# A key tile's block of sums in two parts of 256 queries, one behind each score pair

**Trace summary.** The page is one execution under the profiler, slowest core; times in us unless marked ns, Lnnn a source line. Parts: engine busy times, 40 slices in busy tenths (PEclk is TensorE's granted clock), DMA queues, the critical chain, the costliest instruction groups (busy, mean ns, idle before and its releaser), DMA issues. The chain is left out here.

```text
span 3693.8 us, 52030 instructions
## 1 busy us (share of the span) xinstructions
PE 3455.4 (94%) x20194; PEld 1500.0 (41%) x20194; DVE 2933.3 (79%) x3204; ACT 2450.6 (66%) x4472; POOL 244.4 (7%) x440
## 2 busy tenths in 40 slices
PE   8579999999999999999999999999999799999999
PEld 3223333333333333333333333333332278888887
DVE  6599999999999999999999999999997045555554
ACT  2108888888888888888888888888888622222222
POOL 3200000000000000000000000000000011111100
PEclk8759999999999999999999999999999899999999
DMA  8910000000000010001000100000000231111100
GB/s 208 218 26 13 12 14 11 24 13 13 13 24 21 11 58 14 13 11 60 11 13 17 28 13 13 13 13 13 12 9 4 59 146 42 35 36 36 36 18 12
DMA packets 64088, 125.10 MB, mean 34 GB/s; under 512 B 13447, under 2 KB 25800, under 8 KB 62648
## 3 DMA queue, kind: packets, MB, share of 16 engines
q1 hardware_dynamic: 54920, 102.49, 10.0%
q0 software_dynamic: 8928, 19.35, 1.9%
HBM read 90.59 MB, written 41.16 MB: 36 GB/s over the span
## 5 line engine op out<-in xcount | busy, mean ns | idle before, releaser
L697 DVE TENSOR_REDUCE group_max<-wide 128x2 f32<-128x1024 f32 x2048 | 2408.8, 1219 | 231.2 <-PE wide L521 226.7
L668 ACT ACTIVATE probs<-scores 128x512 f32<-128x512 f32 x4046 | 2202.0, 600 | 436.6 <-PE scores L614 343.4
L614 PE MATMUL scores<-q_sb,k_all 51*128 51x512 f32 x3968 | 989.0, 495 | 97.7 <-ACT probs L668 24.4
L546 PE MATMUL sums<-probs,v_all 128*17 128x512 f32 x8192 | 1078.7, 598 | 1.2 <-ACT probs L668 0.9
L521 PE MATMUL wide<-k_all,q_sb 48*128 48x512 f32 x4096 | 815.8, 456 | 69.8 <-DVE group_max L697 43.5
L614 PEld LDWEIGHTS scores<-q_sb,k_all 51*128 51x128 f32 x3968 | 369.9, 183 | 1233.6 <-ACT probs L668 1204.3
L521 PEld LDWEIGHTS wide<-k_all,q_sb 48*128 48x128 f32 x4096 | 393.4, 189 | 406.0 <-DVE group_max L697 377.1
L1070 ACT ACTIVATE whole_hid<-acc,scale 128x512 f32<-128x512 f32 x128 | 84.7, 689 | 321.7 <-PE acc L951 319.9
L951 PE MATMUL acc<-hid_b,h2T 128*128 128x512 f32 x1024 | 241.6, 397 | 0.0
L951 PE MATMUL acc<-hid_a,h1T 128*128 128x512 f32 x1024 | 240.2, 394 | 0.0
L546 PEld LDWEIGHTS sums<-probs,v_all 128*17 128x17 f32 x8192 | 135.6, 95 | 253.3 <-ACT probs L668 151.3
(11 more groups left out here) (89 smaller groups left out, 1250.9 us busy)
## 6 DMA issues: line engine op xcount, KB each, us to landing
k_all<-k_parts SPq DMA_DIRECT2D x96, 128.0 KB, 5.1
q_sb<-q_parts SPq DMA_DIRECT2D x192, 64.0 KB, 2.9
q_parts<-parts SPq DMA_DIRECT2D x16, 512.0 KB, 5.8
k_parts<-parts SPq DMA_DIRECT2D x16, 512.0 KB, 6.3
heads<-mixed SPq DMA_DIRECT2D x32, 256.0 KB, 2.6
heads_sb<-heads SPq DMA_DIRECT2D x8, 1024.0 KB, 4.9
shares<-shares_dram POOLq DMA_DIRECT2D x112, 64.0 KB, 2.3
xt<-in_xT SPq DMA_DIRECT2D x8, 512.0 KB, 6.6
```

What stands on the lines that cost most here:

```text
L546: last = pe.matmul(sums[32 * j:32 * j + HD + 1, :], v_all[:, g, kt, j], probs[(kt * HG + j) % RING][:], start=(kt == 0), stop=(kt == KT - 1))
L614: pe.matmul(scores[(s + e) % BANKS][:], k_all[rows, g * GP + j, kt * P:(kt + 1) * P], q_sb[g][rows, j], start=True, stop=True).then_inc(sc ...
L668: act.activation(probs[n % RING][:], bank, ACT.Exp, scale=INV_SCALE)\
L697: dve.reduce_max(group_max[:, n], wide[n % 2][:], AX_X).then_inc(wide_free, 1)
```

**Old kernel.**

| | before |
|---|---|
| time, median of 3 runs | 3697.26 us |
| the profiled execution's own time | 3695.36 us |
| its span | 3693.8 us |
| TensorE matmul busy | 3455.4 us (94%) |
| TensorE weight load busy | 1500.0 us (41%) |
| VectorE busy | 2933.3 us (79%) |
| ScalarE busy | 2450.6 us (66%) |
| 1000 to 1900 us: matmul groups of scores / sums / wide, busy | 343.1 / 362.7 / 263.3 us |
| 360 to 1500 us: granted TensorE clock, share of full | 1.00 |

**Reference program.**

```python
scores = softmax(einsum('bhqd,bhkd->bhqk', q, k) * inv_scale, axis=-1)
out = einsum('bhqk,bhkd->bhqd', scores, v)
```

**Modification.**

`sum_over` gets a range of query columns. Instead of one block of four heads with 512 queries behind the second score pair, each key tile makes two blocks of four heads with 256 queries. The first stands behind the first score pair and the first max group; the second behind the second score pair; the second max group comes last. The last unit (`last_unit`) keeps whole blocks.

```diff
-            def sum_over(u, g, kt, turn=True):
-                if kt == 0:
+            def sum_over(u, g, kt, turn=True, cols=slice(0, CH)):
+                if kt == 0 and cols.start == 0:
                     pe.wait_ge(sums_free, u + 1)
-                pe.wait_ge(exps_done, u * SLOTS + slot(kt * HG + HG - 1, turn) + 1 + BANKS)
+                if cols.start == 0:
+                    pe.wait_ge(exps_done, u * SLOTS + slot(kt * HG + HG - 1, turn) + 1 + BANKS)
                 for j in range(HG):
-                    last = pe.matmul(sums[32 * j:32 * j + HD + 1, :], v_all[:, g, kt, j], probs[(kt * HG + j) % RING][:],
-                                     start=(kt == 0), stop=(kt == KT - 1))
-                last.then_inc(probs_free, 1)
+                    last = pe.matmul(sums[32 * j:32 * j + HD + 1, cols], v_all[:, g, kt, j],
+                                     probs[(kt * HG + j) % RING][:, cols],
+                                     start=(kt == 0 and cols.start == 0), stop=(kt == KT - 1 and cols.stop == CH))
+                if cols.stop == CH:
+                    last.then_inc(probs_free, 1)
...
-                    for j in range(GP):
-                        n = kt * HG + j * PAIR
-                        if j == GP - 1 and groups:
-                            for group in groups:
-                                max_group(*group)
...
-                    if kt > 0:
-                        sum_over(u, g, kt - 1, left > 0)
-                    elif not first:
-                        sum_over(u - 1, (g - 1) % NG, KT - 1)
+                    n, groups = kt * HG, groups_beside(c, g, kt, left)
+                    score_pair(n)
+                    for group in groups[:1]:
+                        max_group(*group)
+                    sums_of_previous(kt, slice(0, CH // 2))
+                    turn_at(n + PAIR)
+                    score_pair(n + PAIR)
+                    sums_of_previous(kt, slice(CH // 2, CH))
+                    for group in groups[1:]:
+                        max_group(*group)
```

More of the change, by code:

```diff
@@ L594, in unit, with score_pair @@
                 u = c * NG + g
+                def score_pair(n):
+                    s = slot(n, left > 0)
+                    pe.wait_ge(exps_done, u * SLOTS + s + PAIR)
+                    j = n % HG // PAIR
+                    for e in range(PAIR):
+                        rows = slice(e * HALF, e * HALF + SLOT)
+                        pe.matmul(scores[(s + e) % BANKS][:], k_all[rows, g * GP + j, n // HG * P:(n // HG + 1) * P],
+                                  q_sb[g][rows, j], start=True, stop=True).then_inc(scored, 1)
@@ L596, in unit, with turn_at, sums_of_previous @@
+                def turn_at(n):
+                    if n == TURN_AT and left > 0:
+                        pe.wait_ge(exps_done, u * SLOTS + n + 1)
+                        max_turn(u + 1, n % BANKS, scored)
+                def sums_of_previous(kt, cols=slice(0, CH)):
+                    if kt > 0:
+                        sum_over(u, g, kt - 1, left > 0, cols)
+                    elif not first:
+                        sum_over(u - 1, (g - 1) % NG, KT - 1, True, cols)
                 pe.wait_ge(shift_in, u * 96 + 192)
@@ L597, in unit @@
                 for kt in range(KT):
-                    groups = groups_beside(c, g, kt, left)
-                    for j in range(GP):
-                        n = kt * HG + j * PAIR
-                        if j == GP - 1 and groups:
-                            for group in groups:
-                                max_group(*group)
[L605 to L615, removed]
```

**Forecast.** The prediction took a ring of waits in the key-tile loop, 2.59 us a tile, to bound the kernel. At 2.48 us, 986 tiles save about 115 us, less some 5 us at unit boundaries: 3587 us, range 3520 to 3690.

**After the run.** Faster: a run takes 3.2% less time than it did.

The changed kernel takes 3581.68 us (median of 4 runs, 3580.09 to 3583.96) against 3698.36 us of the kernel before (4 runs): the ratio is 0.9684, with a 95% interval of 0.9668 to 0.9701. It is faster by 116.7 us. Some executions of one kernel got a lower granted TensorE clock (0.96 of full speed on average instead of 0.97) and took about 40 us longer, so the times of two kernels further down spread widely.

The account below looks back on a forecast made before the run.

Parts of the forecast that it names:

- A ring, and no single engine, sets the tile: Key-tile loop before the change: waits from first score pair through exponential, second pair and sums to next first pair, 2.59 us.
- TensorE's new sum: Changed tile, one first score pair to the next: TensorE's pairs, maxima and two halves of the sums take 2.42 us.
- A half costs 0.55 us: Sums block of the changed tile: half the streaming plus a second weight load of 0.13 us, about 0.55 us.
- VectorE closes a ring of about 2.45 us: Changed tile: maxima, two reductions (2.36 us) and the first maxima buffer reused two tiles on, about 2.45 us a tile.
- 2.48 us a tile: Period taken for the changed key-tile loop, 0.11 to 0.12 us less than before on each of 986 tiles.
- some 5 us at unit boundaries: Loss at unit boundaries, where the first half of the sums waits earlier for the copied sums: some 5 us in all.
- the 115 us in the sum: Saving over the 986 tiles of the key-tile loop, at 0.11 to 0.12 us each, before the loss at unit boundaries.
- A longer drain at each switch: Slower case (chance of slower 0.22): TensorE's switches between score and sums tiles add 0.2 us a tile, giving about 3775 us.
- the first ring's predicted 2.40 us: Changed tile: the waits through the first exponential, with one half of the sums and the second maxima, take 2.40 us.

**Why the prediction was right.**

The prediction was 3587 us, about 110 us saved; measured were 3581.68 us and 116.7 us saved. Main cause: before the change the whole block of sums, 0.98 us, stood in a ring of waits of 2.59 us (first score pair, first exponential, second score pair, sums, next first pair) while TensorE idled for the exponential (97.7 us of idle time ahead of the score matmuls, 1.6 us after the change); the change puts one half of the block into each of the tile's two waits, and the tile falls from 2.609 to 2.493 us on average, which over 986 tiles is 114 us. Three runs show that it takes both parts of the change: with the maxima moved but the sums whole behind the second pair the kernel took 3927.63 us, with the sums whole behind the first pair 3925.83 us, and with the sums in halves but both max groups together 3819.02 us, all slower than the 3697 us before. The first two are one run each, but 230 us is far more than the 8 us within which all runs of the kernel before lie.

Point by point:

- *A ring, and no single engine, sets the tile.* Right. With the whole sums and the second max group in that ring the same terms give 2.83 us, and the timeline of the kernel built that way has 2.84 us.
- *TensorE's new sum is 2.42 us.* Slightly short: a steady tile shows 2.45 us (0.56 + 0.33 + 0.24 + 0.33 + 0.56 + 0.43), and 2.44 us is the median when VectorE reduces only half of the columns.
- *A half costs 0.55 us, as its weights load in the open.* Right in size; halves take 0.56 us. The reason is that the halves stand apart: cut but left one behind the other, they took 0.99 us, against 0.98 us for the whole, and that kernel took 3700.32 us, about the time before. A load of sums after scores starts 0.24 us after the scores' load has ended, and the load of scores after sums waits for the sums to stream: so the separation, not the cut, exposes the load. The Trainium skill, TensorEngine Tiling (Array Packing), section Key Properties, says that changing the tiling mode drains the engine, and not a change of tile alone. By that rule sums behind sums need no drain, and sums behind scores (four heads on the columns behind two heads on the rows) do; these numbers agree, though no run changed the layout alone.
- *VectorE closes a ring of about 2.45 us through the first maxima buffer.* Right. In the changed kernel the load for the first maxima begins 0.05 us after the reduction that frees their buffer, in 339 of 361 tiles. From the start of two reductions (2.36 us together), over the first maxima, a half, the second pair, the other half and the second maxima, to the start of the next reductions, it takes 4.94 us for two tiles, 2.47 us each. VectorE is not full: it idles about 0.1 us between two pairs of reductions. With reductions over half of the columns the median tile fell to 2.44 us, so TensorE's own order is only 0.03 us behind this ring.
- *2.48 us a tile, some 5 us at unit boundaries.* The median tile is 2.47 us, and the average with boundaries 2.493 us. From 2.59 to 2.48 us are 0.11 us, which is 108 us over 986 tiles; the 115 us in the sum leaned on the upper end of its 0.11 to 0.12 us. The average fell by 0.116 us. At the unit boundaries the wait of the first half's matmuls for the copied sums adds up to 6.5 us over 31 units, 0.2 us each, against 0.3 us in all before.
- *A longer drain at each switch would make it slower.* It did not come about: the second pair followed a half after 0.56 us. Its price was also added up wrongly: 0.2 us on 2.42 us are 2.62 us and not 2.67, so about 3727 us in place of 3775.

A step was missing, and by luck cost nothing here. The prediction knew one ring through the exponentials; there are two. The next first pair waits for the third exponential as the second pair waits for the first. In the changed kernel that second ring is about 2.41 us (1.19 us from second pair over the third exponential to the first pair, 0.66 us to the sums, 0.56 us for the half), as short as the first ring's predicted 2.40 us. It is a close thing: in 97% of the tiles from 1000 to 1900 us the load of the first pair begins 0.05 us after the third exponential has ended, yet its matmuls start 0.33 us after the second maxima's load, as TensorE's own order has it. With the whole block behind the first pair the second ring is 2.83 us, and with both max groups ahead of the first half 2.65 to 2.72 us: there the times forecast without it (about 3820 and 3690 us) missed by 106 and 129 us.

**What to carry to other kernels.**

When two engines hand work back and forth through a few buffers, write down every ring, one for each place where the producer waits for a buffer, and sum what the producer's order puts into each. A tile can be far from any engine's limit because one ring holds most of the producer's work and its mirror image little; the cure is to spread that work over the waits, in pieces that fit, and a move that empties one ring into the other gains nothing. Before paying for smaller pieces, look at whether they still stand next to work of the same array layout, for it was the separation that cost 0.13 us a tile.

**What the runs showed of the hardware beyond this.**

Cutting matmuls of 512 columns into two of 256, one behind the other with their weights loaded again, cost next to nothing: 0.99 us against 0.98 us, with twice the instructions. And VectorE's reduction over half of the columns took 687 ns against 1220 ns for all of them, so somewhat more than half: as an estimate, 154 ns of each would be a fixed part, if the rest goes by columns (2 x 687 - 1220). Two reductions one behind the other took 2.36 us, and 1.29 us over half of the columns, less than twice one: the second begins before the first has ended.
